# Layer 0 of a graph network: the order of counts, sums, mean and split within a slot, and which bank holds what

## The edit

`group_tiles` is packed in pairs, so that one register load gives two bounds. The count loop is cut in two: the first 4 turns (16 slots) keep the interleaved order, the other 12 turns take the new one. There, TensorE and VectorE do the first group's halves, then all sums of window w, and then the second group's halves; on VectorE the mean and the split stand ahead of the second group. ScalarE copies the product first and the two counts around the split's store. In all of layer 0, the low sums use one bank (`lo0`) and are copied to SBUF by ScalarE ahead of the mean; the bank `hid[:, 0]` holds rows of node ids, against which one operation makes a block's four one-hots; the y product waits for `self_ready` instead of `lo_ready`.

```diff
-        agg_lo = [lo0[:], hid[:, 0, :]]
+        agg_lo = lo0[:]
-        window_ids = [count_ps[:, p * P:(p + 1) * P] for p in range(2)]
+        window_ids = [None if bank is None else [bank[:, p * P:(p + 1) * P] for p in range(2)]
+                      for bank in (hid[:, 0, :], count_ps[:], None)]
...
+            def both_groups(turn, j):
+                def packed(k):
+                    return eng.value_load(group_pairs[0:1, col(turn * 4 + k)], min_val=0,
+                                          max_val=2 ** (2 * TILE_BITS) - 1)
+                if j == 0:
+                    ends[:] = [end_of(packed(0) >> TILE_BITS)]
+                here = packed(j + 1)
+                first, mid, end = ends[0], end_of(here & (2 ** TILE_BITS - 1)), end_of(here >> TILE_BITS)
+                ends[:] = [end]
+                return (first, mid), (mid, end)
...
                 if phase == 1 and (not isinstance(n, int) or n):
-                    pe.wait_ge(lo_ready, n)
+                    pe.wait_ge(self_ready, n)
...
                 if layer == 0:
-                    mm(agg_lo[p][:, 0:1], zeros[:], ones_bf[:, 0:1], start=True, **free)
+                    if not isinstance(n, int) or n:
+                        pe.wait_ge(lo_copied, n)
+                    mm(agg_lo[:, 0:1], zeros[:], ones_bf[:, 0:1], start=True, **free)
...
             def slot_layer0(w, half, p, part):          # TensorE
...
-                if exists(w):
-                    aggregate(0, w, half, p, part, counting)
+                if steps and part[0] == 0:
+                    steps[0]()
+                    aggregate(0, w, half, p, part, steps[1:])
+                elif steps:
+                    steps[0]()
+                    steps[1]()
+                    aggregate(0, w, half, p, part)
+                    steps[2]()
+                    steps[3]()
+                elif exists(w):
+                    aggregate(0, w, half, p, part)
...
-                if layer == 1:
+                ids = window_ids[layer] and window_ids[layer][p]
+                if ids is not None:
...
                         v.tensor_tensor(onehot[:, bass.ds(pair, GROUP), :],
-                                        window_ids[p].unsqueeze(1).to_broadcast([P, GROUP, P]),
+                                        ids.unsqueeze(1).to_broadcast([P, GROUP, P]),
...
             def mean_done(n, p):
-                dve.wait_ge(agg_ready, n + 1)
-                v.tensor_scalar(deg[0:r, :], agg_lo[p][0:r, D:D + 1], 1.0, None, ALU.max).then_inc(deg_ready, 1)
+                dve.wait_ge(lo_copied, n + 1)
+                v.tensor_scalar(deg[0:r, :], lo_sb[p][0:r, D:D + 1], 1.0, None, ALU.max).then_inc(deg_ready, 1)
...
             def slot_layer0(w, half, p, part):          # VectorE
...
+                if steps:
+                    steps[0]()
+                if steps and part[0] == 0:
+                    onehots(0, w, half, p, part, steps[1:])
+                else:
+                    if steps:
+                        steps[1]()
+                    if exists(w):
+                        onehots(0, w, half, p, part)
                 if exists(w - 1):
                     mean_done(w - 1, 1 - p)
                 if exists(w - 4):
                     split_product(1, w - 4, p, part)
+                if steps and part[0] == 1:
+                    steps[2]()
+                    steps[3]()
...
+            def copy_low(n, p):                         # ScalarE
+                r = rows(n)
+                act.wait_ge(agg_ready, n + 1)
+                if not isinstance(n, int) or n >= 2:
+                    act.wait_ge(mean_ready, n - 1)
+                a.copy(lo_sb[p][0:r, :], agg_lo[0:r, 0:D + 1]).then_inc(lo_copied, 1)
...
                 if exists(w - 1):
+                    copy_low(w - 1, 1 - p)
+                if counting and part[0] == 1:
+                    copy_product(1, w - 4, earlier(half, p, 4), p)
+                    copy_rows(w - 1, 1 - p)
+                    relu0(w - 3, 1 - p)
+                    copy_zT(w - 2, p)
+                    copy_rest(1, w - 4, p, part)
+                    if j == 0:
+                        act.wait_ge(counts_stored, turn * 16 + 16)
+                    copy_counts(j * 2)(turn * 8 + j * 2)
+                    store_parts(1, w - 4, p, part)
+                    copy_counts(j * 2 + 1)(turn * 8 + (j * 2 + 1))
+                    if j == 3:
+                        store_counts(turn)
+                    return
```

More of the change, by code:

```diff
@@ L32 @@
 COUNT_RING = 4
+COUNT_PIECED = 4
 def gnn_ffn_program(nc, x, src, dst, w_self, w_neigh, b_gnn, wr, br, w1, b1, w2, b2, out):
@@ L86, in gnn_ffn_program @@
     CLEAN = REJOINED + 4
-    COUNT_LOOPS = [(COUNT_AT, COUNT_END, 4), (COUNT_END, LAST_LOOPED, 2)]
+    COUNT_SPLIT = COUNT_AT + COUNT_PIECED * 4
+    COUNT_LOOPS = [(COUNT_AT, COUNT_SPLIT, 4), (COUNT_SPLIT, COUNT_END, 4), (COUNT_END, LAST_LOOPED, 2)]
+    TILE_BITS = TILES.bit_length()
     DENSE_LOOPS = [(DENSE_AT, DENSE_LAST, 2), (CLEAN, LAST_LOOPED, 2)]
@@ L144, in gnn_ffn_program @@
         y32 = [sb(f"y32_{p}", [P, D]) for p in range(2)]
-        group_tiles = sb("group_tiles", [1, COUNT_GROUPS + 1], I32)
+        group_tiles = sb("group_tiles", [1, COUNT_GROUPS // 2, 2], I32)
+        group_pairs = sb("group_pairs", [1, COUNT_GROUPS // 2 + 1], I32)
+        lo_sb = [sb(f"lo_sb{p}", [P, D + 1]) for p in range(2)]
         skipped = sb("skipped", [1, 2], I32)
@@ L301, in gnn_ffn_program @@
         lo_added = sem("lo_added")
+        lo_copied = sem("lo_copied")
         mid_added = sem("mid_added")
@@ L436, in pair_blocks, with group_bounds, end_of @@
             return first_last
+        def group_bounds(eng):
+            ends = []
+            def end_of(value):
+                return eng.snap(value, min_val=0, max_val=TILES - 1)
+            def both_groups(turn, j):
[8 more added lines that the diff above has]
+                return (first, mid), (mid, end)
+            return both_groups
         TURNS = LAST_LOOPED // (FIN_BUFS * BATCH)
@@ L720, in count_ends, with count_group @@
                 nc.tensor.transpose(count_ps[0:1, 0:P], ends_count, ident[:]).then_inc(group_T, 1)
-            def count_group(g):
-                lo, end = pe_groups(g)
+            def count_group(g, bounds):
+                lo, end = bounds
                 (_, mid), _ = sub_spans(pe, lo, end, 2)
@@ L826, in block_products @@
                         mm(agg[p][:, 0:2 * D], oh, tile_rows[:, :, 0:2 * D], start=False, **flags)
-                        low = agg[p][:, 0:D] if layer else agg_lo[p][:, 0:lo_cols]
+                        low = agg[p][:, 0:D] if layer else agg_lo[:, 0:lo_cols]
                         last = mm(low, oh, tile_rows[:, :, 2 * D:2 * D + lo_cols], start=False, **flags)
@@ L847, in _ @@
                                    for blocks in (PAIRS - DENSE, PADDED_BLOCKS)] for layer in range(1, LAYERS)]
-            def pe_groups(g):
-                return [pe.value_load(group_tiles[0:1, col(g + i)], min_val=0, max_val=TILES - 1) for i in range(2)]
+            pe_groups = group_bounds(pe)
             def slot_layer0(w, half, p, part):
@@ L860, in slot_layer0 @@
                     count_ends()
[L861 to L865, removed]
-                if exists(w):
-                    aggregate(0, w, half, p, part, counting)
+                steps = []
+                if part and part[0] < 2:
+                    turn = part[1] + (0, COUNT_PIECED)[part[0]]
+                    bounds = pe_groups(turn, part[2])
+                    steps = [step for j in range(2) for step in count_group(turn * 8 + (part[2] * 2 + j), bounds[j])]
+                if steps and part[0] == 0:
[9 more added lines that the diff above has]
+                    aggregate(0, w, half, p, part)
             over_windows(pe, 4, COUNT_LOOPS, slot_layer0)
@@ L1133, in onehots @@
                     first = dve.snap(dve_t0 * RING_BLOCKS)
-                if layer == 1:
-                    v.tensor_scalar(window_ids[p], iota_row[:], window_base[:, col(w)], None,
-                                    ALU.add).then_inc(ids_ready, 1)
-                    dve.wait_ge(ids_ready, w - (DENSE - 1))
+                ids = window_ids[layer] and window_ids[layer][p]
+                if ids is not None:
+                    v.tensor_scalar(ids, iota_row[:], window_base[:, col(w)], None, ALU.add).then_inc(ids_ready, 1)
+                    dve.wait_ge(ids_ready, w + ((NT - DENSE) * layer + 1))
                     dve.sem_inc(dve_turn, 1)
@@ L1178, in mean_done @@
                 mean, inv = feat[p][0:r, :], inv_deg[0:r, col(n)]
-                v.tensor_scalar(mean, agg_lo[p][0:r, 0:D], inv, None, ALU.mult).then_inc(lo_added, 1)
+                v.tensor_scalar(mean, lo_sb[p][0:r, 0:D], inv, None, ALU.mult).then_inc(lo_added, 1)
                 dve.wait_ge(lo_added, n + 1)
@@ L1211, in aggregate_done @@
```

(85 more changed lines are left out.)

## The program it belongs to

```python
def _sage_layer(x, src, dst, inv_deg, W_self, W_neigh, b):
    agg = segment_sum(x[src], dst, num_segments=N_NODES)      # 12500 nodes, 200000 edges, sorted by dst
    mean = agg * inv_deg[:, None]
    return x @ W_self + mean @ W_neigh + b                    # D = 256, float32
...
h = layernorm(x)
h = relu(sage(h, W0)); h = relu(sage(h, W1)); h = sage(h, W2)
x = x + h
x = x + ffn(layernorm(x))    # top-k selected nodes, gelu, 256 -> 1024 -> 256
```

## The kernel as it stood

| | |
|---|---|
| measured | 6063.86 us median (6059.19 to 6067.04, 3 runs) |
| profiled execution | 6064.39 us, span 6062.2 us |
| TensorE matmul busy | 4166.2 us (69%) |
| VectorE busy | 2811.4 us (46%) |
| ScalarE busy | 1056.5 us (17%) |
| GpSimd busy | 3912.0 us (65%) |
| mean granted TensorE clock | 0.862 |

### Profiler output for the unedited kernel

One profiled execution on the slowest core, in us unless ns is written; L12 is line 12 of the kernel. 1 busy time (PEld: TensorE's weight loads), 2 busy tenths in 40 slices (PEclk: granted clock), 3 DMA queues, 4 the chain that ended last, 5 costly groups with the idle time before them and its releaser, 6 DMA issues.

```text
span 6062.2 us, 112776 instructions
## 1 busy us (share of the span) xinstructions
PE 4166.2 (69%) x20492; PEld 2675.0 (44%) x20878; DVE 2811.4 (46%) x8126; ACT 1056.5 (17%) x2551; POOL 3912.0 (65%) x4094
## 2 busy tenths in 40 slices
PE   0444566666666667845778766666569999889992
PEld 0122233333333335523556433333257887667772
DVE  7223455555554445512222333344234445666666
ACT  7000011111111112200000100111012223334440
POOL 0777566665544447667777777776777765777760
PEclk9867788888888889976889988888689999999996
DMA  7555455555544446656777666666567775666655
GB/s 243 156 156 145 125 161 165 166 153 152 149 127 133 135 135 182 177 153 186 230 235 246 205 180 181 185 186 171 158 205 221 232 225 154 175 174 176 170 152 173
DMA packets 565085, 1065.85 MB, mean 176 GB/s; under 512 B 154587, under 2 KB 361983, under 8 KB 558527
## 3 DMA queue, kind: packets, MB, share of 16 engines
q0 software_dynamic: 261376, 803.21, 46.2%
q10 hardware_dynamic: 196564, 228.51, 11.0%
q1 hardware_dynamic: 106987, 32.54, 2.3%
HBM read 928.09 MB, written 135.83 MB: 175 GB/s over the span
## 4 chain that ended last, share of the span: by engine, by line
PE 24%; issue 23%; POOL 22%; DMA 9%; DVEq 9%; DVE 9%; ACT 2%; ACTq 1%; POOLq 0%; SPq 0%
POOL gath L619 22%; DMA gath<-table,idx_ring 7%; PE agg L826 6%; PE y L903 4%; PE hid L893 3%; DVE onehot L1155 3%; PE agg L828 3%; DVEq L1155 2%; DVEq L1214 2%; PE lo L765 2%; PE y L678 1%; DMA idx_ring<-idx_dram 1%; DVEq L1258 1%; PE count_ps L765 1%; ACTq L1502 1%
## 5 line engine op out<-in xcount | busy, mean ns | idle before, releaser
L619 POOL DMA_INDIRECT gath<-table,idx_ring x4084 | 3910.5, 958 | 1986.6 <-issue 1380.9
L826 PE MATMUL agg<-gath,onehot 128*128 x4831 | 1980.4, 439 | 985.0 <-SPq L546 799.6
L1155 DVE TENSOR_SCALAR onehot<-iota_row,window_base,dst_f 128x128 f32 x3584 | 1013.8, 360 | 1276.4 <-PE agg L828 478.3
L826 PEld LDWEIGHTS agg<-gath,onehot 128*128 x5216 | 560.4, 107 | 2122.0 <-issue 1788.3
L828 PE MATMUL agg<-gath,onehot 128*128 x3264 | 969.0, 297 | 184.6 <-SPq L546 139.9
L1148 DVE TENSOR_TENSOR onehot<-count_ps,dst_f 128x512 f32 x408 | 282.3, 692 | 827.7 <-PE agg L828 714.7
L903 PE MATMUL y<-w_sb,hidT 128*128 128x256 f32 x1568 | 368.6, 389 | 26.4 <-ACT hidT L1666 25.8
L828 PE MATMUL hid<-gath,onehot 128*128 x924 | 297.8, 322 | 122.4 <-SPq L546 105.6
L828 PEld LDWEIGHTS agg<-gath,onehot 128*128 x3264 | 338.6, 104 | 83.5
L828 PE MATMUL lo<-gath,onehot 128*128 x1028 | 342.0, 333 | 44.4 <-issue 18.9
L893 PE MATMUL hid<-featT,w_gnn 128*128 128x128 f32 x3136 | 366.9, 275 | 0.0
(11 more groups left out here) (182 smaller groups left out, 3962.1 us busy)
## 6 DMA issues: line engine op xcount, KB each, us to landing
gath<-table,idx_ring POOLq DMA_INDIRECT x4084
dense<-counts_dram ACTq DMA_DIRECT2D x50, 1024.0 KB, 6.4
table<-split ACTq DMA_DIRECT2D x194, 192.0 KB
counts_dram<-dense ACTq DMA_DIRECT2D x16, 1600.0 KB, 9.0
rows_f<-y ACTq DMA_DIRECT2D x194, 128.0 KB
dense<-rows_f ACTq DMA_DIRECT2D x48, 512.0 KB, 9.4
table<-gath ACTq DMA_DIRECT2D x24, 768.0 KB, 3.6
xb<-x ACTq DMA_DIRECT2D x97, 128.0 KB
```

Of the source, the lines that this page charges most:

```text
L619: g.indirect_dma_start(gath[:, j, 0:PARTS * D], None, table[layer][:, :], bass.IndirectOffsetOnAxis(ap=idx_ring[:, h, i:i + 1], axis=0)).t ...
L826: mm(agg[p][:, 0:2 * D], oh, tile_rows[:, :, 0:2 * D], start=False, **flags)
L1155: last = v.tensor_scalar(onehot[:, bass.ds(pair, GROUP), :][:, j, :], iota_row[:], window_base[:, col(w)], dst_f[:, bass.ds(tiles, GROUP)] ...
```

## Expected

The order of work on VectorE and TensorE, VectorE tighter, was taken to set the 22 us slot, expected at 18 to 18.5. 48 x 4 = 190 us plus some 20 us came off, predicting 5850 us, range 5750 to 5970.

## Measured

The edit saved 3.3% of the run time.

The changed kernel takes 5858.95 us (median of 4, 5850.12 to 5878.95) against 6061.81 us before: a ratio of 0.9669, 95% interval 0.9643 to 0.9695, or 203 us less. Its profiled execution was the slowest of its four, 5878.95 us; what follows from the traces (185 us between the spans of 6062.2 and 5877.1 us) is therefore a little less than the medians' difference. Every trace is one execution, and the four of the changed kernel lie up to 29 us apart, so differences of that size between two traces say little about the kernels.

The account below looks back on a forecast made before the run.

Parts of the forecast that it names:

- One operation per block for the one-hots: VectorE, layer 0: a block's one-hots in one operation instead of four, 4 blocks at 0.4 us less per slot.
- the estimates per slot: Count slots, VectorE: 3 us of issue, 4 blocks at 0.4 us, 1 us of waits; TensorE: 2 us of split wait.
- no engine is full and VectorE's list of work sets the slot: Layer 0 count slots of about 22 us: TensorE works 646 us of 1000, VectorE 512, GpSimd 513; VectorE is the tighter.
- The 3.5 us of "issue": VectorE after a slot's last split: 3.5 us of idle, read as the four bounds loaded per slot and the small loops.
- about 3 us of issue a slot: VectorE in count slots: one packed bound for four and two-step groups save about 3 us per slot.
- The 339 us of issue: VectorE, 1100 to 2300 us: 339 us of idle before the first count comparison, cited as showing VectorE is tighter.
- The wait of TensorE's y product for the split, 2 us a slot: TensorE in layer 0's count slots: loses most of its 82 + 37 us wait for the split, 2 us a slot.
- Reordering reaches 48 slots at 4 us, 190 us, and the first 16 give 20: Layer 0's count windows: 48 reordered save 4 us each, 190 us; the first 16, closer to the gathers' rate, some 20.
- the new order might lose by sums in one burst against a ring of 16 tiles: Count slots: full ring between bursts, count copies behind the split; slots grow 1.5 us, giving 6130 us; slower 0.06.

## Afterwards

### Why the prediction came out right, and which of its terms did not

The prediction was 5850 us, range 5750 to 5970; measured were 5858.95. The main cause of the gain is that VectorE and TensorE load one packed register value per slot (five in four slots) where they loaded four: with the four loads put back the changed kernel took 5990.03 us, 131 us more, and with the packed loads alone the kernel before went from 6056.23 to 5947.79 us. One operation per block for the one-hots is the second cause (53 us when undone). The total was close in part by luck: the estimates per slot were 3 + 1.6 + 1 us on VectorE and 2 on TensorE, 5.6 or 7.6 us together, the forecast took 4 of them without saying how, and the traces show 3.2 in the 48 reordered slots.

- **That no engine is full and VectorE's list of work sets the slot: right in the main.** Four loads put back on VectorE alone cost 101 us (5960.25 us) of the 131 that they cost on both engines. The 3.5 us of "issue" ahead of a slot's first count comparison were read as the loads of the bounds and the small loops; with the packed loads alone 1.5 us are left at the same place, so about 2 us were the three loads saved. Estimated were about 3 us of issue a slot; the loads gave 131 / 64 = 2.0 us of time a slot. The 339 us of issue were read as standing ahead of the first comparison; the row holds all comparisons, about five a slot, and the longest gaps in it, 9 to 11 us, stand at the turn of the loop, once in four slots.
- **One operation per block for the one-hots: right in kind, half the size.** Estimated were 1.6 us a slot; with four operations a block again the kernel took 5911.83 us, 53 more, at most 0.8 us a slot, and nothing of it showed in the first 16 slots. The row of ids (350 ns of work) and the wait for it (31 us of idle in 52 slots) took part of it back. The Trainium skill, "Perfetto Trace Analysis", section "Optimizing Scalar/DVE Operations", says that each operation carries an overhead for its data access and that grouping into larger ones can help if the engine is saturated. The trace agrees on the overhead, with 691 ns for one operation on 128x512 elements and 1.11 us for four on 128x128; VectorE, 51% busy, was not saturated, and it helped all the same.
- **The wait of TensorE's y product for the split, 2 us a slot: gone, but worth little.** This is the step that failed. It was counted as a gain of the slots with the new order. Three runs show that the wait and the time are nearly independent. With the old order put back in the changed kernel, the wait is gone all the same (1.1 us of idle ahead of the product in 48 slots, from 77.8 us before), and that kernel took 5879.91 us, only 21 us more. With the new order but the old wait condition, loads and one-hots the wait is gone too (2.5 us), and the kernel took 6054.02 us, only 8 us less than the kernel before. With the packed loads alone the wait stays whole (77.5 us), and the kernel gained 108 us. The shorter list of loads does not remove the wait. The changed wait condition and the new order are the likely causes, each where the other is missing; the single low bank, which both kernels without the wait also have, was not run by itself.
- **Reordering reaches 48 slots at 4 us, 190 us, and the first 16 give 20: the sum near, the split off.** The 48 slots gained 153 us in the traces, slots of 19.0 us where 18 to 18.5 were expected, and the first 16, with no new order, 31 us. The new order with nothing of the loads, the one-hots and the changed wait took 6054.02 us against 6061.59, a ratio of 0.9982 (0.9972 to 0.9992).
- **That the new order might lose by sums in one burst against a ring of 16 tiles: right as a sign in the heavy windows, small in size.** In the 24 slots from window 22 to 45 the kernel with the old order took 487.3 us, the changed kernel 500.6. From window 46 to 69, with fewer tiles in a window, the changed kernel took 411.7 and the old order 431.7. The two nearly cancel; each comes from one execution of either kernel. That the full ring of gathered rows is the cause of the first was not isolated; the clock, below, is another part of it.

### What to carry to other kernels

In a loop of short slots, count the register loads on the engine whose list is longest: they are in no busy time and stand as "issue" ahead of the next operation, and packing values that are used together into one word is worth it before any reordering. Price a change of order by the work that it takes off the longest list, and do not add the waits of the other engines as terms of their own: here such a wait of 78 us went with a gain of 8 us in one kernel, and stayed whole in another that gained 108. When one change bundles several edits, undo them one at a time, and try the main ones alone as well: here the order, which most of the edit's lines serve, brought the least.

### What had not been expected of the hardware

**Where the order's gain went.** In the changed kernel TensorE comes to the y product from a stretch of counts in which it does little. Three consecutive stretches of one slot (the sums' end, the second group's counts, the y product), as length, busy time of TensorE, weight loads, VectorE, ScalarE and GpSimd, granted clock and DMA:

```profile
1888.00:1892.90 4.90, 4.63 (x24) 2.51 (x23) 3.26 (x9) 0.80 (x2) 2.92 (x4) 0.83 0.30 86
1892.90:1897.20 4.30, 1.13 (x5) 0.53 (x5) 2.54 (x7) 0.03 (x1) 3.39 (x4) 0.91 0.72 211
1897.20:1900.40 3.20, 3.20 (x7) 1.41 (x7) 1.79 (x5) 0.77 (x2) 2.48 (x3) 0.58 0.61 168
```

TensorE is busy 1.1 of 4.3 us among the counts, and then the granted clock over the product is 0.58, mostly the lower level (1.2 of 2.4 GHz). The timeline of TensorE shows both levels of the same four matmuls in neighbouring slots:

```profile
1805.57 3.77 PE L705 MATMUL y<-w_gnn,featT 128*128 128x512 f32 x4
...
1825.23 1.91 PE L705 MATMUL y<-w_gnn,featT 128*128 128x512 f32 x4
```

Over the 48 slots the product was busy 129 us, and 91 us with the old order put back, where every matmul of it took 599 ns on average instead of 811. With nothing but the new order and the low bank, too, the product rose from 100 us to 139. So the new order pays about 0.8 us a slot for a lower clock over the product.

**The turn of the loop.** Once in four slots, where VectorE goes back to the start of the loop's body, it stands idle much longer, in the kernel before as well (9.28 us in one such slot, with its four loads). The changed kernel:

```profile
1657.35 0.56 DVE L1305 TENSOR_SCALAR dense<-w_sb,dense 128x400 f32 x1
1665.30 0.29 DVE L1303 TENSOR_SCALAR dense<-iota_row,dense 128x128 f32 x1 [7.39 <-issue]
```

Eleven such gaps of 6.8 to 7.7 us in the 48 reordered slots are 79 us of idle time on the engine whose list sets the slot, which the change left in place. The Trainium skill, "Runtime: NRT & Kernel Launch", section "Instruction fetch mechanics", says that a taken branch out of the window of fetched instructions stalls until they are fetched. The trace agrees so far as in these slots VectorE has no other gap of over 4 us ended by "issue"; the branch and one more load of bounds stand at the same place, a shorter body was not tried, and the cause stays open.
